# A state-space stage: one more state's product with C on GpSimd, two silu sessions instead of one, softplus in the step size's own buffer

## The chip, the cores and the metric

The kernel runs on one core of a Trainium2 chip. The metric is the device time of one execution in microseconds. Five engines matter: TensorE (PE in the profile, its weight loads PEld), VectorE (DVE), ScalarE (ACT), GpSimd (POOL) and SyncE (SP), which here only issues DMAs. Each engine works through its own queue in order; they meet at semaphores.

## What is computed

The kernel is a two-layer hybrid model: a bidirectional state-space block, expert feed-forward blocks, a recurrent block and two attention blocks. The change concerns the state-space block alone. For each direction (forward, backward), cut to what matters:

```python
xc, z  = split(x @ in_w.T)                 # 256 inner channels each
u      = silu(conv(xc) + conv_b)           # the inputs
x_dbl  = u @ xp_w.T                        # dt (8), B (16 states), C (16 states)
delta  = softplus(dt @ dtp_w.T + dtp_b)    # the step size
# for every state n of 16, along time:
h[n]   = exp(delta * A[n]) * h[n] + (delta * u) * B[n]
y      = sum_n h[n] * C[n] + u * D
out    = (y * silu(z)) @ out_w.T           # the gate
```

## The kernel before

The 8192 tokens lie in 16 tiles of T = 512 tokens; each tile is done once forward and once backward, so the stage has UNITS = 32 units q. A unit holds 128 partitions x 2 halves x 512 tokens, and runs through its NST = 16 states n. J = 16 q + n numbers all states. Everything is in the function `mamba` (from line 385), where each engine's queue is written out by hand, and where the preparation of unit q+1 (the front) is strewn between the states of unit q.

For each state:
- GpSimd, `drive` (526, its product is line 539): bu = (delta u) x B[n], 128 x 1024, into a ring of BU = 8 buffers. It waits until TensorE has summed state J-8 (line 535). The B rows come by DMA, two states at a time (line 480).
- ScalarE, `decay` (737, line 743): exp(delta A[n]) of each half into one of three PSUM banks, at most three halves ahead of the scans.
- VectorE, `scan` (806, line 811): the recurrence, two scans of 512 columns, in place in bu. Then `weigh` (814, line 817) multiplies the **previous** state by C.
- TensorE, `spread_c` (611, line 618): the C row of state n broadcast to all partitions in a single PSUM bank; it waits until VectorE's last weighing has read that bank. Then `reduce` (621, line 633): adds the weighed state J-4 to the sum in PSUM.

For the states in POOLED_C = (2, 7) (line 398) there is no broadcast: GpSimd itself weighs them (`weigh`, 541, line 548) with C rows that a DMA has spread over the partitions (line 475). It does so LATE = 3 states later, behind the product of state n+3, that is at n = 5 and n = 10.

Once a unit:
- ScalarE at n = 6 (lines 775 to 779): `silu_u` of the next unit, `silu_z` of this unit's gate, then the table for exponential and logarithm is loaded back by hand. Silu needs another table, so a session has two table loads.
- ScalarE at n = 9 to 13: takes the projections of the next unit, and makes softplus as |x|, exp(-|x|), ln(1 + ...) in the buffer `soft` and relu(x) in `pre` (724 to 735).
- GpSimd at n = 11 and 14: splits the projections into parts for TensorE (489, 501). At n = 15, after everything else: `step_size` (510): delta = pre + soft (line 518), then du = delta x u (line 524). ScalarE's first decay of the next unit waits for delta, GpSimd's next products for du.
- VectorE at n = 4: `gated` (819, line 822), the product of the finished sum of the unit before with its gate; it waits for TensorE's sums.
- TensorE at n = 0 to 12: the convolutions, projections and output of the neighbouring units, between the sums (658 to 669).

Of the kernel before, what the change touches and what calls it, by code (L numbers as in the profile page):

```python
# [10 lines left out]
ALU = mybir.AluOpType  # L11
ACT = mybir.ActivationFunctionType
# [5 lines left out]
T = 512  # L18
SEQ_T = T // S
NT = TOK // T  # L20
LEAD = 64

NST = 16
# [4 lines left out]
LN_AND_EXP = "natural_log_exp_and_others"  # L28
# [356 lines left out]
def mamba(nc, mem, X, U):  # L385
# [9 lines left out]
    BU = 8  # L395
    LATE = 3
    DECAYS = 3
    POOLED_C = (2, 7)
    b_rows = mem.scratch["b_rows"]
    with ExitStack() as ctx:  # L400
        def sb(name, shape, dt=F32):
            return ctx.enter_context(nc.sbuf_tensor("mamba_" + name, [D, *shape], dt))
# [3 lines left out]
        delta = sb("delta", [2, 2, T])  # L406
        du = sb("du", [2, 2, T])
        pre = sb("pre", [2, T])
        soft = sb("soft", [2, T])
        xdbl = sb("xdbl", [T])  # L410
        first = sb("first", [T], BF16)
        second = first
# [49 lines left out]
        @block.sync  # L462
        def _(sp):
            def fill(i):
                of_fill = NE * TOK // BLK // FILLS
                sp.dma_start(mem.scratch["pairs"].rearrange("(i k p s) c -> i p k (s c)", i=FILLS, p=128, s=QUART // 2)[i],
                             mem.empty[:, :].unsqueeze(1).to_broadcast([128, 2 * of_fill, QUART // 2 * ROW])).then_inc(mem.filled, 16)

            for q in range(UNITS):
                sp.wait_ge(work_read, position["xdbl", q, 0] + 1 + LEAD)  # L470
                sp.dma_start(b_rows[q % 2], xdbl[32:32 + 2 * NST, :]).then_inc(bc_stored, 16)
                sp.wait_ge(bc_stored, 16 * (q + 1) + LEAD)
                sp.wait_ge(weighed_pool, len(POOLED_C) * (q - 1) + LEAD)
                chosen = b_rows[q % 2, NST + POOLED_C[0]:NST + POOLED_C[1] + 1:POOLED_C[1] - POOLED_C[0], :]
                sp.dma_start(c_rows[:, q % 2, :, :], chosen.unsqueeze(0).to_broadcast([D, len(POOLED_C), T])).then_inc(c_landed[q % 2], 16)
                for c in range(CHUNKS):
                    chunk = q * CHUNKS + c
                    sp.wait_ge(bu_ready, CHUNK * (chunk - SLOTS + 1) + LEAD)
                    rows = b_rows[q % 2, c * CHUNK:(c + 1) * CHUNK, :].rearrange("n t -> (n t)")
                    sp.dma_start(b_all[:, chunk % SLOTS, :, :].rearrange("p n t -> p (n t)"),  # L480
                                 rows.unsqueeze(0).to_broadcast([D, CHUNK * T])).then_inc(b_landed[chunk % SLOTS], 16)
                if 4 <= q < 4 + FILLS:
                    fill(q - 4)

        @block.gpsimd
        def _(pool):
            nc.gpsimd.memset(xpad[:, :, :, :], 0.0).then_inc(zeroed, 1)

            def split_rest(q):
                pool.wait_ge(first_ready, q + 1 + LEAD)  # L490
                pool.sem_inc(PASSED[0], 1)
                pool.wait_ge(work_read, position["xdbl", q, 0] + 1 + LEAD)
                pool.sem_inc(PASSED[0], 1)
                if q >= 1:
                    pool.wait_ge(bu_ready, NST * (q - 1) + 12 + LEAD)
                    pool.sem_inc(PASSED[0], 1)
                nc.gpsimd.tensor_tensor(xdbl[64:128, :], xdbl[64:128, :], first[64:128, :], ALU.subtract).then_inc(rest_ready, 1)
                pool.wait_ge(rest_ready, q + 1 + LEAD)
                pool.sem_inc(PASSED[0], 1)

            def split_last(q):
                pool.wait_ge(second_ready, q + 1 + LEAD)
                pool.sem_inc(PASSED[0], 1)
                pool.wait_ge(rest_ready, q + 1 + LEAD)
                pool.sem_inc(PASSED[0], 1)
                pool.wait_ge(c_ready, C_UNIT * (q - 1) + LEAD)
                pool.sem_inc(PASSED[0], 1)
                nc.gpsimd.tensor_tensor(parts[:, q % 2, :], xdbl[:, :], second[:, :], ALU.subtract).then_inc(parts_ready, 1)

            def step_size(q):  # L510
                d = q % 2
                pool.wait_ge(soft_ready, q + 1 + LEAD)
                pool.sem_inc(PASSED[0], 1)
                pool.wait_ge(soft_step, 3 * q + 3 + LEAD)
                pool.sem_inc(PASSED[0], 1)
                pool.wait_ge(dA_ready, 2 * NST * (q - 1) + LEAD)
                pool.sem_inc(PASSED[0], 1)
                nc.gpsimd.tensor_tensor(delta[:, d, :, :], pre[:, :, :], soft[:, :, :], ALU.add).then_inc(delta_ready, 1)
                if q >= 2:
                    pool.wait_ge(work_ready, position["out", q - 2, 0] + 1 + LEAD)  # L520
                    pool.sem_inc(PASSED[0], 1)
                pool.wait_ge(delta_ready, q + 1 + LEAD)
                pool.sem_inc(PASSED[0], 1)
                nc.gpsimd.tensor_tensor(du[:, d, :, :], delta[:, d, :, :], u[:, d, :, :], ALU.mult).then_inc(du_ready, 1)

            def drive(q, n):
                J = NST * q + n
                if n == 0:
                    pool.wait_ge(du_ready, q + 1 + LEAD)
                    pool.sem_inc(PASSED[0], 1)  # L530
                if n % CHUNK == 0:
                    chunk = J // CHUNK
                    pool.wait_ge(b_landed[chunk % SLOTS], 16 * (chunk // SLOTS + 1) + LEAD)
                    pool.sem_inc(PASSED[0], 1)
                pool.wait_ge(summed, J - BU + 1 + LEAD)
                pool.sem_inc(PASSED[0], 1)
                slot, row = place(J)
                b = b_all[:, slot, row, :].unsqueeze(1).to_broadcast([D, 2, T])
                nc.gpsimd.tensor_tensor(bu[:, J % BU, :, :], du[:, q % 2, :, :], b, ALU.mult).then_inc(bu_ready, 1)  # L539

            def weigh(J):
                pool.wait_ge(scanned, 2 * J + 2 + LEAD)
                pool.sem_inc(PASSED[0], 1)
                q, n = J // NST, J % NST
                pool.wait_ge(c_landed[q % 2], 16 * (q // 2 + 1) + LEAD)
                pool.sem_inc(PASSED[0], 1)
                c = c_rows[:, q % 2, POOLED_C.index(n), :].unsqueeze(1).to_broadcast([D, 2, T])
                nc.gpsimd.tensor_tensor(bu[:, J % BU, :, :], bu[:, J % BU, :, :], c, ALU.mult).then_inc(weighed_pool, 1)

            split_rest(0)  # L550
            split_last(0)
            step_size(0)
            for q in range(UNITS):
                more = q + 1 < UNITS
                for n in range(NST):
                    J = NST * q + n
                    drive(q, n)
                    if n == 11 and more:
                        split_rest(q + 1)
                    if n == 14 and more:  # L560
                        split_last(q + 1)
                    if J >= LATE and by_pool(J - LATE):
                        weigh(J - LATE)
                    if n == 15 and more:
                        step_size(q + 1)
            for J in range(NST * UNITS - LATE, NST * UNITS):
                if by_pool(J):
                    weigh(J)
# [106 lines left out]
        def _(act):  # L675
# [47 lines left out]

            def softplus_abs(q):
                act.wait_ge(work_read, position["dt", q, 1] + 1 + LEAD)
                nc.scalar.activation(soft[:, :, :], pre[:, :, :], ACT.Abs).then_inc(soft_step, 1)

            def softplus_exp(q):
                act.wait_ge(soft_step, 3 * q + 1 + LEAD)
                nc.scalar.activation(soft[:, :, :], soft[:, :, :], ACT.Exp, scale=-1.0).then_inc(soft_step, 1)  # L730

            def softplus_ln(q):
                act.wait_ge(soft_step, 3 * q + 2 + LEAD)
                nc.scalar.activation(soft[:, :, :], soft[:, :, :], ACT.Ln, bias=mem.one, scale=1.0).then_inc(soft_step, 1)
                nc.scalar.activation(pre[:, :, :], pre[:, :, :], ACT.Relu).then_inc(soft_ready, 1)

            def decay(q, n):
# [29 lines left out]
            for q in range(UNITS):  # L767
                more = q + 1 < UNITS
                for n in range(NST):
# [2 lines left out]
                        take_gate(q, 1)  # L772
                    if more and n in (3, 5):
                        take_conv(q + 1, int(n > 3))
                    if n == 6:
                        if more:
                            silu_u(q + 1)
                        silu_z(q)
                        nc.scalar.preload_act_table_set(LN_AND_EXP)
                    if n == 10 and q >= 1:  # L780
                        out(q - 1)
# [2750 lines left out]
```

## Time and profile before

| what | us |
|---|---|
| median of 3 runs (5615.66 to 5622.42) | 5618.39 |
| the profiled execution | 5612.7 |
| its span | 5610.9 |
| TensorE busy in the span | 4795.4 |
| VectorE busy | 4215.8 |
| GpSimd busy | 3273.0 |
| ScalarE busy | 3087.8 |
| line 539, GpSimd, driven inputs, x512 | 1198.0 |
| line 811, VectorE, scans, x1024 | 1188.9 |
| line 817, VectorE, weighing, x448 | 536.0 |
| line 743, ScalarE, decays, x1024 | 682.7 |

The times of the profile are of one execution and are counted from the start of its span. The state-space stage lies between 106 us (first scan) and 1862 us (last gating product). Shares of busy time over the whole span say little of it, since the other stages have other limits.

### The profile page before, as it was taken

The page shows a single profiled execution, that of the slowest core. Times are in us where ns is not written, and L with a number is a line of the kernel's source. Part 1 is how long each engine was busy: PE and PEld are TensorE (multiplying, and loading weights), DVE is VectorE, ACT ScalarE, POOL GpSimd, SP SyncE. Part 2 cuts the span into 40 slices and gives each one's busy share as a digit, 9 for nine tenths or more (in the row PEclk, how much of TensorE's full clock was granted, in tenths as well). Part 3 has the DMA queues.
Part 4 walks back from the last instruction along what each step waited for, and adds up shares of the span by engine and source line. Part 5 has one row for each costly group of instructions (what it writes and reads, how often), then busy time and mean ns, then how long its engine had stood idle before and what let it go on. Part 6 is the DMA issues. An engine that isn't in the chain of part 4 may idle for free. (4 is left out here: it accounts for less than half of the span.)

```text
span 5610.9 us, 80167 instructions
## 1 busy us (share of the span) xinstructions
PE 4795.4 (85%) x23963; PEld 2654.9 (47%) x24074; DVE 4215.8 (75%) x6665; ACT 3087.8 (55%) x5278; POOL 3273.0 (58%) x2333
## 2 busy tenths in 40 slices
PE   5888888989888897998887999976997799975997
PEld 2333333333333353445443555544885355543885
DVE  4999999999999685047765888866885566665885
ACT  5666666666666465245644778742332577752331
POOL 5988889898988453124433444445443555646343
PEclk8999999999999999999988999977997899997997
DMA  2233433432222000100002333203663343412665
GB/s 100 90 121 115 138 127 122 130 110 87 88 88 88 0 1 22 70 0 1 1 11 66 90 89 94 70 27 105 191 196 124 92 98 97 98 29 84 192 194 179
DMA packets 226591, 508.31 MB, mean 91 GB/s; under 512 B 32656, under 2 KB 90384, under 8 KB 214544
## 3 DMA queue, kind: packets, MB, share of 16 engines
q1 hardware_dynamic: 207056, 464.92, 27.2%
q0 software_dynamic: 18176, 37.79, 1.9%
q8 instruction: 189, 3.10, 0.2%
q14 instruction: 210, 1.72, 0.1%
q10 hardware_dynamic: 960, 0.79, 0.1%
HBM read 381.73 MB, written 121.63 MB: 90 GB/s over the span
## 5 line engine op out<-in xcount | busy, mean ns | idle before, releaser
L539 POOL TENSOR_TENSOR mamba_bu<-mamba_du,mamba_b_all 128x1024 f32<-128x1024 f32 x512 | 1198.0, 2360 | 172.6 <-PE psum L633 145.6
L811 DVE TENSOR_TENSOR_SCAN mamba_bu<-psum,mamba_bu 128x512 f32<-128x512 f32 x1024 | 1188.9, 1204 | 67.0 <-POOL mamba_bu L539 33.0
L633 PE MATMUL psum<-mamba_bu,consts 128*128 128x512 f32 x2048 | 961.1, 592 | 8.1 <-issue 4.9
L743 ACT ACTIVATE psum<-mamba_delta,A 128x510 f32<-128x510 f32 x1024 | 682.7, 683 | 373.9 <-DVE mamba_bu L811 360.6
L2035 POOL DMA_INDIRECT results<-ffn_moe_y_rows,ffn_moe_row_of x312 | 302.8, 970 | 484.5 <-DVE ffn_moe_y_rows L2192 409.0
L633 PEld LDWEIGHTS psum<-mamba_bu,consts 128*128 128x128 f32 x2048 | 391.4, 191 | 343.6 <-issue 325.5
L2127 ACT ACTIVATE ffn_moe_act<-ffn_moe_act 128x512 f32<-128x512 f32 x344 | 216.8, 630 | 609.9 <-DVE ffn_moe_act L2156 609.9
L817 DVE TENSOR_TENSOR mamba_bu<-mamba_bu,psum 128x1024 f32<-128x1024 f32 x448 | 536.0, 1196 | 2.7 <-PE psum L618 0.5
L2591 POOL TENSOR_TENSOR loc_q_bd<-loc_q_max,weights_l1a 128x512 fp32r<-128x512 f32 x256 | 275.1, 1104 | 361.6 <-DVE loc_q_max L2847 357.3
L2591 POOL TENSOR_TENSOR cau_q_bd<-cau_q_max,weights_l1b 128x512 fp32r<-128x512 f32 x256 | 258.5, 1043 | 240.5 <-DVE cau_q_max L2847 170.5
L2838 DVE TENSOR_REDUCE cau_top<-psum 128x2 f32<-128x512 f32 (+1 forms) x384 | 258.4, 691 | 183.2 <-PE psum L2661 165.7
L2658 PE MATMUL psum<-consts 128*128 128x256 bf16 (+1 forms) x1024 | 273.4, 308 | 78.8 <-DVE cau_top L2838 34.3
L2838 DVE TENSOR_REDUCE loc_top<-psum 128x2 f32<-128x512 f32 (+1 forms) x384 | 261.0, 686 | 93.4 <-PE psum L2661 83.5
L2251 POOL DMA_INDIRECT pairs<-ffn_sent,ffn_slots x256 | 253.9, 992 | 131.8 <-issue 75.6
L2077 PEld LDWEIGHTS psum<-ffn_moe_w_down,ffn_moe_act 128*128 128x128 f32 x2496 | 320.3, 191 | 19.4
L2077 PE MATMUL psum<-ffn_moe_w_down,ffn_moe_act 128*128 128x128 f32 x2496 | 328.0, 275 | 0.0
L618 PE MATMUL psum<-mamba_parts,consts 128*128 128x512 bf16 x384 | 148.0, 385 | 204.9 <-DVE mamba_bu L817 204.9
L2156 DVE TENSOR_SCALAR ffn_moe_act<-psum 128x512 f32<-128x512 f32 x344 | 237.0, 689 | 109.8 <-PE psum L2046 109.7
L2755 ACT ACTIVATE psum<-consts 128x512 f32<-128x512 bf16 x508 | 305.7, 602 | 16.2
L2044 PE MATMUL psum<-ffn_moe_x,ffn_moe_w_gu 128*128 128x512 f32 x624 | 276.2, 443 | 2.9 <-DVE ffn_moe_x L2151 2.9
L2752 ACT ACTIVATE loc_powers<-psum 128x512 f32<-128x512 f32 x384 | 226.9, 592 | 89.4 <-PE psum L2687 82.4
L618 PEld LDWEIGHTS psum<-mamba_parts,consts 128*128 128x128 bf16 x448 | 43.1, 96 | 477.9 <-DVE mamba_bu L817 341.1
(444 smaller groups left out, 11259.0 us busy)
## 6 DMA issues: line engine op xcount, KB each, us to landing
mamba_b_all<-b_rows SPq DMA_DIRECT2D x256, 512.0 KB, 4.4
ffn_moe_w_gu<-gate_up_parts SPq DMA_DIRECT2D x78, 1024.0 KB, 5.3
pairs<-empty_rows SPq DMA_DIRECT2D x16, 2112.0 KB, 10.4
ffn_moe_got<-pairs SPq DMA_DIRECT2D x78, 264.0 KB, 3.0
ffn_moe_w_down<-in_l_moe SPq DMA_DIRECT2D x78, 256.0 KB, 2.7
mamba_c_rows<-b_rows SPq DMA_DIRECT2D x32, 512.0 KB
qk_rows<-loc_qk SPq DMA_DIRECT2D x16, 1024.0 KB, 8.2
ffn_moe_back<-results SPq DMA_DIRECT2D x32, 512.0 KB, 4.8
```

Source lines behind the costliest of these rows:

```text
L539: nc.gpsimd.tensor_tensor(bu[:, J % BU, :, :], du[:, q % 2, :, :], b, ALU.mult).then_inc(bu_ready, 1)
L633: last = nc.tensor.matmul(ysum[:, h, :], mem.ident, bu[:, J % BU, h, :], start=False, stop=(n == NST - 1), skip_group_check=True)
L743: nc.scalar.activation(by_seq(dA[i % DECAYS])[:, :, 1:S], by_seq(delta[:, q % 2, h, :])[:, :, 1:S], ACT.Exp, scale=mem.A[:, q % 2, h * NST ...
L811: nc.vector.tensor_tensor_scan(bu[:, J % BU, h, :], dA[i % DECAYS], bu[:, J % BU, h, :], 0.0, ALU.mult, ALU.add).then_inc(scanned, 1)
L817: nc.vector.tensor_tensor(bu[:, J % BU, :, :], bu[:, J % BU, :, :], c_bc.unsqueeze(1).to_broadcast([D, 2, T]), ALU.mult).then_inc(weighed_ ...
L2035: nc.gpsimd.indirect_dma_start(results, bass.IndirectOffsetOnAxis(row_of[:, b % RING, s:s + 1], 0), y_rows[:, b % RING, s, :], None).then_ ...
L2044: nc.tensor.matmul(to, weights[0], x[:, i % 2, 0, :], start=True, stop=False)
L2077: last = nc.tensor.matmul(mem.bank[4 + i % 2][:, s * D:(s + 1) * D], act[:, g % 4, s * 128:(s + 1) * 128], w_down[:, i % HELD, c * D:(c + ...
L2591: last = nc.gpsimd.tensor_tensor(q_bd[:, s % 2, g, :, :], q_max[:, s % 2, g, :].unsqueeze(1).to_broadcast([128, GH, 128]), w["quarter"].un ...
L2658: nc.tensor.matmul(to[:, :, c * 128:(c + 1) * 128], mem.ident16, mask.unsqueeze(1).to_broadcast([128, n, 128]), start=(m == 0), stop=False ...
L2755: nc.scalar.activation(mem.bank[T_BANK[number % 2]].rearrange("p (h q) -> p h q", h=GH), t_seeds[number + 2].unsqueeze(1).to_broadcast([12 ...
L2838: nc.vector.tensor_reduce(top[:, s % 2, MAX_ROW + g + 32 * i:MAX_ROW + g + 32 * (i + n - 1) + 1:32], mem.bank[S_BANK[number % 2]].rearrang ...
```

## The change

One more state, 12, is weighed on GpSimd; the C rows' buffer and DMA grow from two rows to three. The silu of the gate moves from n = 6 to n = 2 of the same unit, as a session of its own with its own table loads; the silu of the inputs stays at n = 6. The buffer `soft` is gone: softplus is made in the step size's own buffer `delta`, for which ScalarE waits for the readers of the unit before the last, and GpSimd adds in place.

```diff
-    POOLED_C = (2, 7)
+    POOLED_C = (2, 7, 12)
...
-        soft = sb("soft", [2, T])
...
-                chosen = b_rows[q % 2, NST + POOLED_C[0]:NST + POOLED_C[1] + 1:POOLED_C[1] - POOLED_C[0], :]
+                chosen = b_rows[q % 2, NST + POOLED_C[0]:NST + POOLED_C[-1] + 1:POOLED_C[1] - POOLED_C[0], :]
...
-                nc.gpsimd.tensor_tensor(delta[:, d, :, :], pre[:, :, :], soft[:, :, :], ALU.add).then_inc(delta_ready, 1)
+                nc.gpsimd.tensor_tensor(delta[:, d, :, :], pre[:, :, :], delta[:, d, :, :], ALU.add).then_inc(delta_ready, 1)
...
             def softplus_abs(q):
                 act.wait_ge(work_read, position["dt", q, 1] + 1 + LEAD)
-                nc.scalar.activation(soft[:, :, :], pre[:, :, :], ACT.Abs).then_inc(soft_step, 1)
+                act.wait_ge(du_ready, q - 1 + LEAD)
+                act.wait_ge(dA_ready, 2 * NST * (q - 1) + LEAD)
+                nc.scalar.activation(delta[:, q % 2, :, :], pre[:, :, :], ACT.Abs).then_inc(soft_step, 1)
...
-                    if n == 6:
-                        if more:
-                            silu_u(q + 1)
+                    if n == 2:
                         silu_z(q)
+                        nc.scalar.preload_act_table_set(LN_AND_EXP)
+                    if n == 6 and more:
+                        silu_u(q + 1)
                         nc.scalar.preload_act_table_set(LN_AND_EXP)
```

The steps exp and ln of softplus change in the same way as the first one, from `soft` to `delta`.

## Rows read from the trace of the kernel before

**Rows 1.** Table of windows, 700 to 800 us: busy us and instructions of each engine
```profile
core 0: us, PE busy (x) PEld busy (x) DVE busy (x) ACT busy (x) POOL busy (x), PEclk, DMA share, GB/s
700.00:800.00 100.00, 89.07 (x211) 36.53 (x213) 96.64 (x87) 64.26 (x94) 88.45 (x40) 1.00 0.39 129
```

**Rows 2.** Timeline of VectorE: start, us, instruction [idle before it, releaser]
```profile
106.22 4.58 DVE L811 TENSOR_TENSOR_SCAN mamba_bu<-psum,mamba_bu 128x512 f32<-128x512 f32 x4 [32.95 <-POOL mamba_bu L539]
...
173.88 1.23 DVE L822 TENSOR_TENSOR mamba_du<-psum,mamba_z 128x1024 f32<-128x1024 f32 x1 [0.50 <-PE psum L633]
...
748.56 1.19 DVE L817 TENSOR_TENSOR mamba_bu<-mamba_bu,psum 128x1024 f32<-128x1024 f32 x1
749.67 2.33 DVE L811 TENSOR_TENSOR_SCAN mamba_bu<-psum,mamba_bu 128x512 f32<-128x512 f32 x2
...
759.75 2.33 DVE L811 TENSOR_TENSOR_SCAN mamba_bu<-psum,mamba_bu 128x512 f32<-128x512 f32 x2
762.00 1.19 DVE L817 TENSOR_TENSOR mamba_bu<-mamba_bu,psum 128x1024 f32<-128x1024 f32 x1
...
769.83 4.71 DVE L811 TENSOR_TENSOR_SCAN mamba_bu<-psum,mamba_bu 128x512 f32<-128x512 f32 x4
...
1761.81 1.23 DVE L822 TENSOR_TENSOR mamba_du<-psum,mamba_z 128x1024 f32<-128x1024 f32 x1 [0.50 <-PE psum L633]
```

**Rows 3.** List of waits, 160 to 1840 us: in total, times, longest
```profile
POOL mamba_bu L539 <- PE psum L633: 143.6, 91, 3.8
...
DVE mamba_bu L811 <- ACT psum L743: 32.2, 30, 1.1
...
DVE mamba_du L822 <- PE psum L633: 14.9, 30, 0.5
```

**Rows 4.** Timeline of GpSimd, first unit and one boundary between units
```profile
103.79 13.88 POOL L539 TENSOR_TENSOR mamba_bu<-mamba_du,mamba_b_all 128x1024 f32<-128x1024 f32 x6 [0.37 <-POOL mamba_du L524]
...
732.54 2.36 POOL L539 TENSOR_TENSOR mamba_bu<-mamba_du,mamba_b_all 128x1024 f32<-128x1024 f32 x1 [0.90 <-PE psum L633]
734.86 2.35 POOL L548 TENSOR_TENSOR mamba_bu<-mamba_bu,mamba_c_rows 128x1024 f32<-128x1024 f32 x1
737.16 2.36 POOL L539 TENSOR_TENSOR mamba_bu<-mamba_du,mamba_b_all 128x1024 f32<-128x1024 f32 x1
...
749.29 2.37 POOL L539 TENSOR_TENSOR mamba_bu<-mamba_du,mamba_b_all 128x1024 f32<-128x1024 f32 x1
751.60 2.37 POOL L518 TENSOR_TENSOR mamba_delta<-mamba_pre,mamba_soft 128x1024 f32<-128x1024 f32 x1
...
756.88 11.60 POOL L539 TENSOR_TENSOR mamba_bu<-mamba_du,mamba_b_all 128x1024 f32<-128x1024 f32 x5 [0.37 <-POOL mamba_du L524]
```

**Rows 5.** Timeline of TensorE: broadcast of state 0, sum of state 2
```profile
763.34 0.38 PE L618 MATMUL psum<-mamba_parts,consts 128*128 128x512 bf16 x1 [1.34 <-DVE mamba_bu L817]
...
785.23 1.88 PE L633 MATMUL psum<-mamba_bu,consts 128*128 128x512 f32 x4
```

**Rows 6.** Timeline of ScalarE: a decay of state 2, the silu session
```profile
764.36 0.69 ACT L743 ACTIVATE psum<-mamba_delta,A 128x510 f32<-128x510 f32 x1 [1.55 <-DVE mamba_bu L811]
...
779.81 1.28 ACT L702 ACT_TABLE_LOAD   x1
781.10 1.06 ACT L702 ACTIVATE mamba_u<-mamba_u 128x1024 f32<-128x1024 f32 x1
782.07 1.04 ACT L706 ACTIVATE mamba_z<-mamba_z 128x1024 f32<-128x1024 f32 x1
783.12 1.28 ACT L779 ACT_TABLE_LOAD   x1
784.42 2.74 ACT L743 ACTIVATE psum<-mamba_delta,A 128x510 f32<-128x510 f32 x4
```

**Rows 7.** Timeline of SyncE: the C load
```profile
738.51 0.37 SPq L475 DMA_DIRECT2D mamba_c_rows<-b_rows  x1
```

**Rows 8.** DMA issues on the page: queue, count, KB each, us to landing
```profile
mamba_b_all<-b_rows SPq DMA_DIRECT2D x256, 512.0 KB, 4.4
```

More of the change, by code:

```diff
@@ L725, in softplus_abs @@
                 act.wait_ge(work_read, position["dt", q, 1] + 1 + LEAD)
-                nc.scalar.activation(soft[:, :, :], pre[:, :, :], ACT.Abs).then_inc(soft_step, 1)
+                act.wait_ge(du_ready, q - 1 + LEAD)
+                act.wait_ge(dA_ready, 2 * NST * (q - 1) + LEAD)
+                nc.scalar.activation(delta[:, q % 2, :, :], pre[:, :, :], ACT.Abs).then_inc(soft_step, 1)
             def softplus_exp(q):
                 act.wait_ge(soft_step, 3 * q + 1 + LEAD)
-                nc.scalar.activation(soft[:, :, :], soft[:, :, :], ACT.Exp, scale=-1.0).then_inc(soft_step, 1)
+                nc.scalar.activation(delta[:, q % 2, :, :], delta[:, q % 2, :, :], ACT.Exp, scale=-1.0).then_inc(soft_step, 1)
             def softplus_ln(q):
                 act.wait_ge(soft_step, 3 * q + 2 + LEAD)
-                nc.scalar.activation(soft[:, :, :], soft[:, :, :], ACT.Ln, bias=mem.one, scale=1.0).then_inc(soft_step, 1)
+                nc.scalar.activation(delta[:, q % 2, :, :], delta[:, q % 2, :, :], ACT.Ln, bias=mem.one, scale=1.0).then_inc(soft_step, 1)
                 nc.scalar.activation(pre[:, :, :], pre[:, :, :], ACT.Relu).then_inc(soft_ready, 1)
```

## The prediction

> **What bounds the kernel now.** The change touches one stage only, the state-space stage, which fills roughly the first third of the span. I read first the table of windows over it: in a stretch of 100 us VectorE is busy for 96.6, GpSimd for 88.5, TensorE for 89.1 and ScalarE for 64.3, at the full granted clock [rows 1]. VectorE looks like the bound, but GpSimd and TensorE are close behind, so the busy shares alone don't say what a microsecond taken from VectorE is worth.
>
> Next I read VectorE's own timeline. The gating product (line 822) comes once a unit. Its first occurrence starts at 173.88 and its thirtieth at 1761.81, so 29 periods take 1587.93 us: 54.76 us a unit, with next to no scatter [rows 2]. The stage is a machine with a fixed beat, and the question is which loop of waits sets the beat.
>
> Then the list of waits. VectorE waits for only two things in a unit: 32.2 / 30 = 1.07 us for ScalarE's decays and 14.9 / 30 = 0.50 us for TensorE ahead of the gating product. GpSimd waits 143.6 us for TensorE's sums, about three times a unit, 4.8 us a unit in all [rows 3]. The last is the row that matters. GpSimd makes the driven inputs b*u of state n into a ring of eight buffers, so its product n may only start when TensorE has summed state n-8 (line 535).
>
> Last, the timelines of GpSimd and TensorE beside VectorE's. They show a loop through four points; I name states by their number in a unit.
> (a) GpSimd's product of state 10 waits 0.90 us for TensorE's sum of state 2, and starts at 732.54. From there GpSimd is gapless apart from short issue gaps: the weighing of state 7, products 11 to 15, the two splits, the step size (751.60) and its product with u, then the next unit's product 0 at 756.88 [rows 4]. That is 24.34 us start to start.
> (b) The next unit's first scan needs that product. It starts at 759.75 [rows 2], 2.87 us after the product's start. In the first unit, where the scan demonstrably waited for the product, the distance is 106.22 - 103.79 = 2.43 us [rows 2, 4]. So GpSimd is ahead of VectorE at the unit's boundary by only **0.44 us**.
> (c) Behind that scan VectorE weighs state 15 (762.00) [rows 2]; this frees the single bank of broadcast C rows, and TensorE, which had waited, starts the broadcast for state 0 at 763.34 [rows 5]. From the scan to there: 3.59 us.
> (d) From 763.34 TensorE's rows follow each other without any idle bracket (sums, the next unit's convolutions, skip products, the projection) until the sum of state 2 that starts at 785.23 [rows 5]. Product 10 of this unit follows one period after 732.54, at 787.30: 23.96 us after 763.34.
> The loop sums to 24.34 + 2.43 + 3.59 + 23.96 = 54.32 us, and with the spare 0.44 to the 54.76 that were read. So today VectorE, between states 8 and 15, closes the loop, but a loop through GpSimd that is just 0.44 us shorter runs beside it.
>
> **The change part by part.**
>
> *State 12 weighed on GpSimd.* VectorE loses one product a unit, worth 749.67 - 748.56 = 1.11 us start to start [rows 2]; TensorE loses one broadcast. GpSimd gains one product. With a delay of three states it is queued at n = 15: behind product 15 and **ahead of the step size**. What stands behind it in GpSimd's queue is the step size of the next unit, its product with u and the next unit's product 0; behind these wait ScalarE's first decay and VectorE's first scan, and behind the scan, in VectorE's queue, the weighing of state 15 that TensorE waits for. Its input is no wait: at 751.60 the scans of state 12 are done, since those that start at 749.67 are state 13's [rows 2]. Its price is that of the two products of this kind that are there: 737.16 - 734.86 = 2.30 us start to start, and from product 15 to the step size it is 2.31 [rows 4]. I take 2.31. All of it lies in stretch (a), in which GpSimd never waits. The loop through GpSimd becomes 54.32 + 2.31 = 56.63 us, 1.87 us longer than today's period. VectorE's saving only makes it wait longer at the boundary.
>
> *The sessions of silu apart.* Today both silu stand in one session at n = 6: table load, u, gate, table load. It occupies ScalarE from 779.81 to 784.42, 4.61 us [rows 6], and is what VectorE waits 1.07 us for [rows 3]. Without the gate (782.07 to 783.12) it is 1.05 us shorter [rows 6], and I expect the wait to fall to about zero, with bounds of 0 and 1.07 saved a unit. This too lies on VectorE, off the GpSimd loop, since the sum of state 2 comes ahead of what it delays. The new session at n = 2 adds two loads and the gate's silu: the present session less the silu of u (781.10 to 782.07, 0.97), 4.61 - 0.97 = 3.64 us [rows 6]. ScalarE's last decay of state 2 starts at 764.36 and takes 0.69; the session would then end at 768.69 and the first decay of state 3 at 769.38. VectorE asks for it at 769.83 [rows 2, 6]. It is hidden with 0.45 us to spare, and behind that stands the 0.50 us that VectorE waits for TensorE ahead of the gating product [rows 3]. If that cover is gone, the cost is at most the 1.07 us that the longer session costs now: bounds 0 and 1.07, and I take 0, as the rows fit.
>
> The Trainium skill speaks against a second session: its page "ScalarE: Activation LUTs", section "What ACT_TABLE_LOAD costs", gives 1283 ns for the load and about 1380 ns of drain, 2.66 us for each switch. The trace shows the load (779.81 to 781.10) but no drain beside it. By that price a session of two switches and one silu would be an estimated 6.4 us and would overrun the spare time; by the rows it doesn't.
>
> *Softplus in the step size's buffer.* Same instructions and sizes. The two added waits of ScalarE ask for work of the unit before the last, long done; no cost, bounds 0 and nothing visible. The buffer that goes (4 KB a partition) pays for the third C row (4 KB).
>
> *The wider C load.* SP's queue issues it at 738.51, ahead of the next unit's B rows [rows 7]; it grows from 512 to 768 KB. A B load of 512 KB lands in 4.4 us [rows 8], so the first B rows may come some 2 us later, while product 0 stands at 756.88, 18 us behind. Hidden; without that cover 2 us a unit.
>
> **The sum.** There are 31 boundaries between 32 units: 31 x 1.87 = 58.0 us lost. In the last unit no boundary follows and VectorE keeps its 1.11 us: -1.1. Together **+57 us**. The profiled execution has 5612.7 us (span 5610.9), so 5669.7 there; the median of the three runs shown, 5618.4, lies 5.7 above it, so I forecast **5675 us**. Bounds for this case: the spare time could be read as 0.15 to 0.75 us, the products as 2.30 to 2.34, so 1.55 to 2.2 a boundary, 48 to 68 us, 47 to 67 with the last unit. With the runs' own scatter of some 4 us that is 5661 to 5690.
>
> **Rivals.**
> *Faster: GpSimd keeps up.* If GpSimd's product 0 came in time, VectorE's savings would show: 1.11 and between 0 and 1.07, some 1.5 a unit (between states 0 and 8 TensorE is as full as VectorE), 48 us, 5570. For it: GpSimd idles 4.8 us a unit, more than the 2.31 added. Against: that idle time stands at states 5, 8 and 10, ahead of the stretch that gets the new product. It decides from the point where GpSimd starts product 10 some 3.4 us earlier (2.31 + 1.5 - 0.44), and the sum of state 2 forbids that. Chance 0.08.
> *No change.* The new product falls into a gap after all, and the 0.44 us hold the rest: 5618. The rows show no such gap from 732.54 to 756.88. Chance 0.05.
> *Slower still: the session at n = 2 overruns.* The first scan of state 3 waits as the one after n = 6 does now, 1.07 us less the 0.50 of cover, or in full: 0.57 to 1.07 a unit on top, 18 to 34 us, about 5700. Against it stand 0.45 us of room. The Trainium skill's price of a switch, named above, would lead here. Chance 0.05.
>
> **How the numbers follow.** The forecast has 0.82, the rivals 0.08, 0.05 and 0.05. A range of 5655 to 5697 holds the forecast's own bounds and the lower half of the overrun, and leaves out the faster case and no change. A measurement of this kernel tells about 0.2% (11 us) from no change. Slower by over 0.2%: 0.82 + 0.05 = 0.87. Within: 0.05. Faster: 0.08.
>
> **What would show it.** Right: the gating products stand 56.6 us apart; VectorE's first scan of a unit waits for GpSimd's line 539 by 2.9 to 3.9 us (1.87 and the savings of 1.0 to 2.1), about 100 us in all; its wait for line 743 is gone; GpSimd's wait for TensorE is still there, some 4.4 us a unit; product 0 starts 26.65 us after product 10. Wrong: the period falls under 54.76 us, or VectorE's first scan waits for nothing (then stretch (a) was not what I took it for), or a wait of about 1 us appears ahead of the scans of state 3 (the session overran), or GpSimd waits for a B load.

## The result, and the profile after

The changed kernel takes **5712.7 us** (median of 4 runs, 5710.8 to 5717.8) against 5620.4 for the kernel before, measured beside it (4 runs, 5615.7 to 5624.1): a ratio of **1.0169 [1.0157, 1.0181]**, slower by 92 us where +57 was forecast. Between the two profiled executions it is 5713.2 - 5612.7 = 100.5 us.

The head of the page after: span, then each engine's busy time, share and instructions.

```profile
span 5711.4 us, 80340 instructions
...
PE 4839.4 (85%) x24042; PEld 2675.5 (47%) x24042; DVE 4182.1 (73%) x6633; ACT 3166.9 (55%) x5340; POOL 3347.5 (59%) x2365
```

VectorE is busy 33.7 us less than before (4215.8) and GpSimd 74.5 more (3273.0), as the edit says: 32 products of 1.1 and 2.3 us. The loss is not in the work but in the waits.

VectorE's timeline in the kernel after (start, us, instruction, idle before it and its releaser): the first and the thirtieth gating product, and a boundary between units; the scan at 741.66 is of state 0.

```profile
178.35 1.23 DVE L824 TENSOR_TENSOR mamba_du<-psum,mamba_z 128x1024 f32<-128x1024 f32 x1 [0.49 <-PE psum L632]
...
741.66 2.34 DVE L813 TENSOR_TENSOR_SCAN mamba_bu<-psum,mamba_bu 128x512 f32<-128x512 f32 x2 [3.25 <-POOL mamba_bu L538]
743.92 1.20 DVE L819 TENSOR_TENSOR mamba_bu<-mamba_bu,psum 128x1024 f32<-128x1024 f32 x1
...
751.92 2.33 DVE L813 TENSOR_TENSOR_SCAN mamba_bu<-psum,mamba_bu 128x512 f32<-128x512 f32 x2
...
755.58 2.34 DVE L813 TENSOR_TENSOR_SCAN mamba_bu<-psum,mamba_bu 128x512 f32<-128x512 f32 x2 [1.33 <-ACT psum L744]
...
1862.10 1.23 DVE L824 TENSOR_TENSOR mamba_du<-psum,mamba_z 128x1024 f32<-128x1024 f32 x1 [0.49 <-PE psum L632]
```

The beat is (1862.10 - 178.35) / 29 = **58.06 us**, against 54.76 before and 56.63 forecast: 31 x 3.30 - 1.1 = 101 us, the whole loss between the two profiled executions. VectorE now waits 3.25 us for state 0's product, as forecast; rows 2 had no wait there. The stage's waits after, 160 to 1900 us (in total, times, longest), answer to [rows 3]:

```profile
POOL mamba_bu L538 <- PE psum L632: 170.4, 120, 3.0
DVE mamba_bu L813 <- POOL mamba_bu L538: 98.3, 30, 3.6
DVE mamba_bu L813 <- ACT psum L744: 40.0, 30, 1.3
...
DVE mamba_du L824 <- PE psum L632: 14.9, 30, 0.5
```

GpSimd's timeline after, answering to [rows 4]: product 10, the weighing of state 7, product 11; product 15, the new weighing of state 12, step size and du; the next unit's product 0.

```profile
712.64 2.36 POOL L538 TENSOR_TENSOR mamba_bu<-mamba_du,mamba_b_all 128x1024 f32<-128x1024 f32 x1 [0.90 <-PE psum L632]
714.96 2.35 POOL L547 TENSOR_TENSOR mamba_bu<-mamba_bu,mamba_c_rows 128x1024 f32<-128x1024 f32 x1
717.26 2.35 POOL L538 TENSOR_TENSOR mamba_bu<-mamba_du,mamba_b_all 128x1024 f32<-128x1024 f32 x1
...
729.41 2.36 POOL L538 TENSOR_TENSOR mamba_bu<-mamba_du,mamba_b_all 128x1024 f32<-128x1024 f32 x1
731.73 2.34 POOL L547 TENSOR_TENSOR mamba_bu<-mamba_bu,mamba_c_rows 128x1024 f32<-128x1024 f32 x1
734.03 2.35 POOL L517 TENSOR_TENSOR mamba_delta<-mamba_pre,mamba_delta 128x1024 f32<-128x1024 f32 x1
736.56 2.36 POOL L523 TENSOR_TENSOR mamba_du<-mamba_delta,mamba_u 128x1024 f32<-128x1024 f32 x1 [0.18 <-POOL mamba_delta L517]
739.29 9.27 POOL L538 TENSOR_TENSOR mamba_bu<-mamba_du,mamba_b_all 128x1024 f32<-128x1024 f32 x4 [0.37 <-POOL mamba_du L523]
...
770.67 2.36 POOL L538 TENSOR_TENSOR mamba_bu<-mamba_du,mamba_b_all 128x1024 f32<-128x1024 f32 x1 [0.91 <-PE psum L632]
```

Stretch (a), product 10 to product 0, is 739.29 - 712.64 = 26.65 us: to the hundredth the forecast. Stretch (b) is 2.37, (c) 3.60. What is longer than forecast is **(d)**, from the broadcast of state 0 to the next product 10: 770.67 - 745.26 = 25.41 us instead of 23.96. It lies in TensorE's timeline, which answers to [rows 5]:

```profile
738.70 1.88 PE L632 MATMUL psum<-mamba_bu,consts 128*128 128x512 f32 x4
745.26 0.58 PE L617 MATMUL psum<-mamba_parts,consts 128*128 128x512 bf16 x1 [4.68 <-DVE mamba_bu L819]
745.64 3.17 PE L632 MATMUL psum<-mamba_bu,consts 128*128 128x512 f32 x4
...
768.61 1.88 PE L632 MATMUL psum<-mamba_bu,consts 128*128 128x512 f32 x4
```

From the broadcast to the sum of state 2 it takes 23.35 us; before it took 785.23 - 763.34 = 21.89 [rows 5]. The four matmuls of one sum take 3.17 us at 745.64, and 1.88 at 738.70 and 768.61. The table of windows after (columns as in [rows 1]; the granted clock is the third number from the end) shows why:

```profile
740.00:745.00 5.00, 0.57 (x2) 0.00 (x0) 3.34 (x3) 1.80 (x3) 5.00 (x3) 0.98 0.02 6
745.00:746.00 1.00, 0.74 (x2) 0.66 (x3) 1.00 (x2) 0.00 (x0) 1.00 (x1) 0.50 0.89 336
746.00:747.00 1.00, 1.00 (x2) 0.33 (x1) 1.00 (x2) 0.70 (x2) 1.00 (x2) 0.50 0.56 148
747.00:748.00 1.00, 1.00 (x2) 0.33 (x1) 1.00 (x2) 1.00 (x1) 1.00 (x1) 0.50 0.03 12
748.00:749.00 1.00, 1.00 (x3) 0.40 (x2) 1.00 (x2) 0.99 (x2) 0.57 (x2) 0.89 0.00 0
749.00:750.00 1.00, 1.00 (x4) 0.44 (x3) 1.00 (x2) 0.98 (x2) 1.00 (x1) 1.00 0.21 86
```

TensorE idles for 4.68 us behind VectorE, which waits for GpSimd, and then works for some 3 us at 0.50 of its clock, its lower level of 1.2 GHz. That happens at all 30 boundaries between 160 and 1860 us (0.50 to 0.62 over 3 us in each). Before, it idled 1.34 us there [rows 5], and the clock was 1.00 [rows 1]. So a second theory stood beside the forecast's: 1.87 us a unit are the product's place in GpSimd's queue, and **1.46 us a unit are TensorE's clock, an effect of the new wait**.

### The profile page after: what moved, and what is told of

The parts are those of the page before. It is cut to its first block and busy times, and to the rows that moved or that the text cites. A ratio compares the mean times of both kernels' runs of the same rounds, so it can differ in the third digit from the quotient of the medians.

```text
span 5711.4 us, 80340 instructions
## 1 busy us (share of the span) xinstructions
PE 4839.4 (85%) x24042; PEld 2675.5 (47%) x24042; DVE 4182.1 (73%) x6633; ACT 3166.9 (55%) x5340; POOL 3347.5 (59%) x2365
## 5 line engine op out<-in xcount | busy, mean ns | idle before, releaser
L632 PE MATMUL psum<-mamba_bu,consts 128*128 128x512 f32 x2048 | 1004.5, 615 | 0.0
L632 PEld LDWEIGHTS psum<-mamba_bu,consts 128*128 128x128 f32 x2048 | 407.8, 199 | 390.9 <-issue 378.8
L819 DVE TENSOR_TENSOR mamba_bu<-mamba_bu,psum 128x1024 f32<-128x1024 f32 x416 | 498.9, 1199 | 23.2 <-PE psum L617 21.9
L617 PE MATMUL psum<-mamba_parts,consts 128*128 128x512 bf16 x416 | 166.4, 400 | 290.1 <-DVE mamba_bu L819 290.1
```

The costliest lines, as they stand in the source:

```text
L632: last = nc.tensor.matmul(ysum[:, h, :], mem.ident, bu[:, J % BU, h, :], start=False, stop=(n == NST - 1), skip_group_check=True)
L819: nc.vector.tensor_tensor(bu[:, J % BU, :, :], bu[:, J % BU, :, :], c_bc.unsqueeze(1).to_broadcast([D, 2, T]), ALU.mult).then_inc(weighed_ ...
```

## The experiments

None of these kernels leaves out part of the computation. Comparisons are with runs of the kernel before on the same chip (5615.0 us for the first four, 5619.5 for the next four, 5616.2 for the last three).

**Each half of the change alone.**

```diff
-    POOLED_C = (2, 7, 12)
+    POOLED_C = (2, 7)
```

> The two silu sessions and softplus in the step size's buffer, with states 2 and 7 alone on GpSimd. Theory (the stage's beat is set by a loop GpSimd - VectorE - TensorE - GpSimd that is only 0.44 us shorter than the beat before, and the second session is hidden): at most 0.44 us a unit is gained, 14 us, about 5605; VectorE's wait of 1.07 us for the decay after the session goes, and a wait for GpSimd's line 538 takes its place. Rival A (the second session with its two table loads costs time, and is the part of the loss that was not forecast, 1.4 us a unit): 5618 + 43 = about 5660. Rival B (VectorE alone sets the beat): 0.5 to 1.07 us a unit gained, 5585 to 5602.

Measured: 5606.5 us, 0.9984 [0.9975, 0.9993]; beat 54.37. GpSimd's timeline in this kernel, from product 0 on:

```profile
752.51 11.62 POOL L538 TENSOR_TENSOR mamba_bu<-mamba_du,mamba_b_all 128x1024 f32<-128x1024 f32 x5 [0.37 <-POOL mamba_du L523]
```

VectorE's timeline there, the first scan:

```profile
754.98 2.33 DVE L813 TENSOR_TENSOR_SCAN mamba_bu<-psum,mamba_bu 128x512 f32<-128x512 f32 x2
```

The scan starts 2.47 us behind the product: the spare 0.44 is as good as used up, and the beat lies next to that of the GpSimd loop (54.32 by the forecast's sum). VectorE waits for no decay any more, at n = 2 or n = 6. But the named wait for line 538 did not appear. In its place VectorE waits once a unit for TensorE's broadcast, 19.8 us in 32 times, where the kernel before had none between 160 and 1840 us:

```profile
788.04 1.22 DVE L819 TENSOR_TENSOR mamba_bu<-mamba_bu,psum 128x1024 f32<-128x1024 f32 x1 [0.62 <-PE psum L617]
```

So a second loop, through VectorE and TensorE alone, is as long as the one through GpSimd to a few hundredths of a us. Which of the two sets the beat of this kernel was not tested.

```diff
-                    if n == 2:
+                    if n == 6:
+                        if more:
+                            silu_u(q + 1)
                         silu_z(q)
                         nc.scalar.preload_act_table_set(LN_AND_EXP)
-                    if n == 6 and more:
-                        silu_u(q + 1)
```

> State 12 on GpSimd and softplus in the step size's buffer, but both silu in one session at n = 6 as before. Theory (the loss is all of state 12's product: 1.87 us of waiting for GpSimd at each unit's boundary, and 1.4 us because TensorE comes out of that wait at half its clock): as the changed kernel, about 5713. Rival A (the second session is the 1.4 us): 5713 - 43 = about 5670.

Measured: 5717.2 us, 1.0178 [1.0163, 1.0194]; beat 58.02. State 12 alone makes the whole loss; the kernel above shows that two sessions, softplus in place and their waits cost nothing.

**TensorE kept busy through the wait.** The kernel after, with five matmuls (a filler) into a free bank ahead of the broadcast of state 0; what they write is overwritten unread.

```diff
+                    if n == 0 and q >= 1 and more:
+                        idle_bank = claim(("conv", q + 1, 0))
+                        for _ in range(5):
+                            nc.tensor.matmul(idle_bank, mem.ident, mem.conv_in[:, 0, 0:2, :].rearrange("p k c -> p (k c)"),
+                                             start=True, stop=True, skip_group_check=True)
```

> The changed kernel; TensorE, which waits idle for about 4.7 us at each unit's boundary, runs five matmuls into a free bank there, whose result is overwritten unread. Nothing else is touched. Theory (the idle wait costs TensorE its clock, and the first matmuls after it run at half the rate): the granted clock stays at 1.00 over the boundary, the broadcast of state 0 to the sum of state 2 take 23.6 us again instead of 25.1, the beat is the forecast 56.6 us, 1.4 us less than in the changed kernel: about 5670 to 5675. Rival C (the slow matmuls come from something else, as the wider C load or the second session): no gain, about 5713, or more if the five matmuls delay the broadcast.

Measured: 5668.1 us, 1.0091 [1.0076, 1.0107]; beat 56.56 (56.63 forecast). In its VectorE timeline the wait for GpSimd stands as it was:

```profile
727.37 2.34 DVE L818 TENSOR_TENSOR_SCAN mamba_bu<-psum,mamba_bu 128x512 f32<-128x512 f32 x2 [3.26 <-POOL mamba_bu L538]
```

In TensorE's, the filler stands in the wait, and the way from the broadcast to the sum of state 2 is 752.86 - 730.96 = 21.90 us, that of the kernel before (21.89; the 23.6 and 25.1 expected count to the sum's end):

```profile
726.11 4.45 PE L657 MATMUL psum<-conv_in,consts 128*128 128x512 f32 x10
730.96 0.38 PE L617 MATMUL psum<-mamba_parts,consts 128*128 128x512 bf16 x1 [0.40 <-DVE mamba_bu L824]
731.18 1.88 PE L632 MATMUL psum<-mamba_bu,consts 128*128 128x512 f32 x4
...
752.86 1.88 PE L632 MATMUL psum<-mamba_bu,consts 128*128 128x512 f32 x4
```

This separates the two theories. Without the fall of the clock the change costs 53 us, close to the +57 of the forecast's sum; the other 0.0078 of the ratio (44 us; by the beats, 1.50 x 31 = 46) are the clock.

**The weighing of state 12 later**, behind the next unit's product 1 (n = 12 + 5), without and with filler (two matmuls).

```diff
+            def delay(J):
+                return LATE + 2 if J % NST == 12 else LATE
...
-                    if J >= LATE and by_pool(J - LATE):
-                        weigh(J - LATE)
+                    for late in (LATE, LATE + 2):
+                        if J >= late and by_pool(J - late) and late == delay(J - late):
+                            weigh(J - late)
```

> The changed kernel with one product moved: GpSimd weighs state 12 behind the next unit's product 1 instead of behind product 15, so that the step size and product 0 stand ahead of it as before. Same work on every engine. Theory (it is the place in GpSimd's queue that costs, not the work: GpSimd has 4.8 us of waiting a unit at states 5, 8 and 10): product 0 follows product 10 by 24.3 us again, TensorE waits no longer than 1.5 us, its clock stays at 1.00, the beat is 54.3 us: 5600 to 5608, a little under before. Rival D (GpSimd has no room for a third product wherever it stands): VectorE waits for products 1 to 4 instead, by up to 2 us a unit: about 5680.

Measured: 5703.6 us, 1.0150 [1.0137, 1.0164]: missed by some 100 us. Stretch (a) is back at 24.33 us (773.39 to 797.72), as expected, but the loss hardly moved. At the boundary TensorE has three waits of 1.48, 1.25 and 2.37 us in a row, and its sum of state 12 then waits for GpSimd's late weighing. TensorE's timeline of this kernel:

```profile
737.82 0.39 PE L621 MATMUL psum<-mamba_parts,consts 128*128 128x512 bf16 x1 [1.48 <-DVE mamba_bu L823]
...
741.18 0.39 PE L621 MATMUL psum<-mamba_parts,consts 128*128 128x512 bf16 x1 [1.25 <-DVE mamba_bu L823]
...
745.66 0.59 PE L621 MATMUL psum<-mamba_parts,consts 128*128 128x512 bf16 x1 [2.37 <-DVE mamba_bu L823]
746.70 3.78 PE L636 MATMUL psum<-mamba_bu,consts 128*128 128x512 f32 x4 [0.45 <-POOL mamba_bu L547]
```

Its table of windows, columns as in [rows 1]:

```profile
745.50:752.50 7.00, 6.39 (x8) 2.63 (x9) 5.71 (x6) 5.61 (x6) 7.00 (x4) 0.51 0.23 75
```

The clock fell here too, for 7 us.

> State 12 weighed behind the next unit's product 1 (as in the run that moved it alone, 5704), with two matmuls into a free bank ahead of the broadcast of state 0. Theory: what that run lost is TensorE's clock (0.51 of full from 745.5 to 752.5 in its trace) and a wait of TensorE's sum of state 12 for GpSimd; with the clock kept only the second is left. From product 10 to product 0 24.3 us, 7.0 to the end of the late weighing, 23.75 from the sum of state 12 to the next product 10: a beat of 55.1 us, about 5628. Rival: the clock is not it, and the time stays near 5700.

Measured: 5626.8 us, 1.0017 [1.0007, 1.0026]; beat 55.2, clock 1.00. As the clock theory said: two idle matmuls a unit are worth 0.0133 of the ratio, 75 us. Out of its place in stretch (a), and without the fall of the clock, the third state loses almost nothing against the kernel before. Beside the kernel that leaves it out (0.9984) it still loses 0.0033, some 19 us: it doesn't gain there either.

**Other states on GpSimd.** First (2, 12), the edit below; then (1, 4, 12) with state 12 as late as above, its C rows in two DMAs, without and with one filler matmul; then (1, 4).

```diff
-    POOLED_C = (2, 7, 12)
+    POOLED_C = (2, 12)
```

> The changed kernel with states 2 and 12 alone on GpSimd (7 goes back to VectorE). Between product 10 and the next unit's product 0 stands one weighing, as before the change. Theory (the length of that stretch sets the loop): 24.3 us from product 10 to product 0 again, a beat of about 54.3 to 54.4 us, 5600 to 5610, VectorE waiting for product 0 by about 0.5 to 1 us. Rival E (it is the weighing of state 12 ahead of the step size that hurts, not the sum of the stretch): 2.3 us a unit later as in the changed kernel, over 5670.

Measured: 5715.6 us, 1.0174 [1.0157, 1.0191]; beat 58.1. This missed the forecast's loop: I had counted GpSimd's gapless stretch from product 10, so taking the weighing of state 7 out of it should have made room for state 12. The time is that of rival E. TensorE's clock fell here as in the changed kernel, behind a wait of 4.08 us. Its GpSimd timeline, products 10 and 11:

```profile
773.61 2.36 POOL L538 TENSOR_TENSOR mamba_bu<-mamba_du,mamba_b_all 128x1024 f32<-128x1024 f32 x1 [0.91 <-PE psum L632]
778.12 2.36 POOL L538 TENSOR_TENSOR mamba_bu<-mamba_du,mamba_b_all 128x1024 f32<-128x1024 f32 x1 [2.15 <-PE psum L632]
```

Where the weighing stood, GpSimd now waits 2.15 us for TensorE's sum of state 3. The weighing of state 7 had lain in a wait. The stretch that counts begins at **product 11**: 22.03 us to product 0 after the change (717.26 to 739.29), 756.88 - 737.16 = 19.72 before [rows 4], and 22.01 here.

> The changed kernel with other states on GpSimd: 1 and 4, which are weighed at n = 4 and n = 7, just ahead of GpSimd's waits for TensorE at products 5 and 8, and 12, weighed behind the next unit's product 1. Between product 10 and the next unit's product 0 no weighing is left, so the loop through GpSimd falls to about 22 + 2.4 + 3.6 + 23.8 = 51.8 us and VectorE sets the beat: 54.76 less 0.97 (state 12) and about 0.5 (the shorter session) = 53.3 us. Theory, if TensorE keeps its clock: 5618 - 1.45 x 32 = about 5571. If TensorE falls to half its clock at the boundary as in the run that moved state 12 alone: 1.4 to 3.4 us a unit more, 5615 to 5680. Rival D (a third product never fits GpSimd): over 5650 with GpSimd's waits for TensorE gone.

> As the run before (states 1, 4 and a late 12 on GpSimd), with one matmul of 0.86 us into a free bank ahead of the broadcast of state 0, whose result is overwritten unread. Theory: the granted clock stays at 1.00 and the beat is 53.3 us: about 5571, whatever the run without it gives; if that one keeps its clock by itself, the same time as that one. If the matmul delays the broadcast: up to 0.9 us a unit more, 5600.

Measured: 5625.2 us, 1.0011 [1.0001, 1.0020], and 5623.3, 1.0004 [0.9995, 1.0014]. The beat is 54.86 in both, except that four of 29 units of the first, the one without filler, take 56.55: there TensorE's clock fell to 0.50. With the filler it is 1.00 in all of them. Both missed the gain that I expected, for the same reason: with the filler too product 11 waits 2.15 us for the sum of state 3, product 0 follows 19.7 us after it, as before, and TensorE's sum of state 12 waits 0.67 us for the late weighing.

> The changed kernel with states 1 and 4 alone on GpSimd and nothing reordered: the control of the run before. Theory: 19.72 from product 11 to product 0, 2.43 to the scan, 3.59 to the broadcast of state 0, 28.37 to product 11: a beat of 54.1 us, 5618 - 0.65 x 31 = about 5598. If the reordering is what gains in the run before, this one lies about 20 us above it.

Measured: 5618.4 us, 1.0003 [0.9993, 1.0013]. Missed. GpSimd has room here (the first scan starts 3.23 us after its product), but VectorE, without a weighing between two scans, asks for decays sooner. Its timeline behind the two sessions:

```profile
721.28 2.34 DVE L813 TENSOR_TENSOR_SCAN mamba_bu<-psum,mamba_bu 128x512 f32<-128x512 f32 x2 [0.72 <-ACT psum L744]
...
736.02 2.34 DVE L813 TENSOR_TENSOR_SCAN mamba_bu<-psum,mamba_bu 128x512 f32<-128x512 f32 x2 [1.21 <-ACT psum L744]
```

The sessions are hidden with (2, 7), not with (1, 4).

**The sums of early states brought forward**: TensorE's output projection moved from n = 6 to n = 10, the dt projections to n = 8 and 9, the gate's to n = 12 and 13, with states (1, 4), and with (1, 4) and a late 13. ScalarE's taking of the output moves with it, from n = 10 to n = 12.

```diff
-                    if n == 6 and q >= 1:
+                    if n == 10 and q >= 1:
...
-                        if n in (7, 8):
-                            project_dt(q + 1, n - 7)
-                        if n in (11, 12):
-                            project_gate(q + 1, n - 11)
+                        if n in (8, 9):
+                            project_dt(q + 1, n - 8)
+                        if n in (12, 13):
+                            project_gate(q + 1, n - 12)
```

> The same reordered queue of TensorE with states 1 and 4 alone on GpSimd, none late. Theory: the loop through GpSimd is 52.0 us, VectorE with 14 weighings has 53.5 of its own and sets the beat: 5618 - 1.25 x 32 = about 5578. If a third state on GpSimd is worth nothing even here, the same time as the run with three.

> States 1, 4 and 13 on GpSimd (13 weighed behind the next unit's product 1, whose sum TensorE wants only at n = 1), both silu sessions as in the changed kernel, and TensorE's queue reordered: the output projection of the unit before (2.57 us) goes from n = 6, ahead of the sum of state 3, to n = 10, where TensorE has idle time; the two dt projections and the two gate projections move one state back. Theory as corrected by the last runs (GpSimd runs gapless for 19.72 us from product 11 to the next unit's product 0, and product 11 waits for TensorE's sum of state 3): with that sum 2.1 us earlier the loop falls to about 52.0 us, VectorE's own work with 13 weighings is about 52.4, so a beat of 52.4 and 5618 - 2.3 x 32 = about 5545. With a fall of TensorE's clock at the boundary 1.4 us a unit more, 5590. If TensorE's chain is not what holds GpSimd: about as the run with 1, 4 and a late 12, 5625.

Measured: 5643.8 us, 1.0049 [1.0032, 1.0065], and 5671.8, 1.0095 [1.0073, 1.0118]. Both missed by far. GpSimd's timeline of the second:

```profile
768.77 2.36 POOL L540 TENSOR_TENSOR mamba_bu<-mamba_du,mamba_b_all 128x1024 f32<-128x1024 f32 x1 [1.00 <-PE psum L638]
...
773.28 2.36 POOL L540 TENSOR_TENSOR mamba_bu<-mamba_du,mamba_b_all 128x1024 f32<-128x1024 f32 x1 [1.03 <-PE psum L638]
776.41 2.36 POOL L519 TENSOR_TENSOR mamba_delta<-mamba_pre,mamba_delta 128x1024 f32<-128x1024 f32 x1 [0.77 <-PE psum L598]
```

The waits moved from the early products to those behind product 11, and to the step size, which now waits for the later projection. In the second kernel TensorE's clock also fell, in 18 of 29 units; those take 57.3 to 57.6 us, the others 55.7. In the first it fell in two of 29, and the others take 55.7 too. Such a fall, in its table of windows with columns as in [rows 1]:

```profile
730.00:735.00 5.00, 4.73 (x8) 2.14 (x9) 4.90 (x6) 3.66 (x4) 5.00 (x3) 0.66 0.31 100
```

So about 1.6 us x 16 = 26 us, almost all by which the second is slower than the first (28 us), goes with the clock. All this was read from the traces; no filler was put into these two, and what sets their 55.7 was not tested.

Of all kernels of this section only the first (split sessions, states 2 and 7) is faster than the kernel before, by 0.16%: it keeps all of the change except state 12.

## Why the prediction missed

- **The loop through GpSimd: right.** The third product costs 2.31 us ahead of the hand-over, 26.65 us from product 10 to product 0, and VectorE waits 3.28 us a unit for it (98.3 us in all; 2.9 to 3.9 and about 100 forecast). With the clock held up, the beat is 56.56 us where 56.63 was forecast.
- **The failed step is (d)**, "23.96 us after 763.34", taken over unchanged from the kernel before. It measured 25.41. I named the broadcast that waits behind VectorE, and so TensorE's longer idle time, but not what that does to TensorE itself: half clock for the next 3 us, on the path to the sum that product 10 waits for. 1.45 us x 31 = 45 us is the term that the sum lacked; by the kernel with the filler it is worth 44 us. The range reached to 5697 for another reason, the overrun of the session, and didn't hold it.
- **The anchor of stretch (a)** was named wrongly: it is product 11, by the sum of state 3. Before and after the change the weighing of state 7 fills the time between the two, so the price came out the same; the kernel with states 2 and 12 showed the difference.
- **Rival "GpSimd keeps up": excluded.** GpSimd waits more for TensorE than before (170.4 us against 143.6 [rows 3]; 5.7 us a unit, 4.4 forecast, 4.2 in the kernel with the filler), and none of it in the stretch that got the product. For the same reason "no change" is out: the product met no gap.
- **Rival "the session at n = 2 overruns": excluded**, though its 5700 was nearest in size. The scan of state 3 at 751.92 has no idle time before it, and state 12 without the second session loses as much. ScalarE's timeline after, the session:

```profile
746.28 0.69 ACT L744 ACTIVATE psum<-mamba_delta,A 128x510 f32<-128x510 f32 x1 [1.55 <-DVE mamba_bu L813]
746.99 1.28 ACT L705 ACT_TABLE_LOAD   x1
748.28 1.06 ACT L705 ACTIVATE mamba_z<-mamba_z 128x1024 f32<-128x1024 f32 x1
749.36 1.28 ACT L778 ACT_TABLE_LOAD   x1
750.65 1.30 ACT L744 ACTIVATE psum<-mamba_delta,A 128x510 f32<-128x510 f32 x2
```

It takes 750.65 - 746.99 = 3.66 us (3.64 forecast), and the next decays are done about when the scan of state 3 asks. A table load is 1.28 us and the next instruction follows 1.29 to 1.30 behind it. The Trainium skill's figure of 2.66 us a switch ("ScalarE: Activation LUTs", section "What ACT_TABLE_LOAD costs") doesn't show here: its load does, its drain doesn't.
- **"Its wait for line 743 is gone": half right.** The wait behind n = 6 is gone. A new one of 1.33 us stands ahead of state 4, where ScalarE waits for a convolution on the slowed TensorE. In the filler kernel it is not there, so it came with the clock.
- **Softplus in place and the wider C load: free**, as forecast; the kernel that has softplus in place without the wider load gains, and the one with both and the filler lies within 4 us of the sum. The load alone was not tested.

## What to carry to other kernels

Price a new wait also on the engine that goes idle behind it: here the product's place in the queue cost 1.80 us a unit with the clock held up, and the fall of TensorE's clock behind the wait another 1.50. An unread filler in the wait tells the two apart. An instruction is free where its engine waits anyway and costs its full time between a late input and a hand-over, so look for the last wait ahead of the hand-over before choosing its place in the queue. Where three engines stand close to the beat, moving work moved the wait: of eight kernels with other places for GpSimd's products with C, none was faster than before.

## What the runs showed of the hardware

In the changed kernel TensorE's clock fell to its lower level once a unit, in the middle of a full stage: to 0.50 for some 3 us, behind waits of 1.48, 1.25 and 4.68 us with one broadcast and one sum between them. With state 12 late it fell to 0.51 for 7 us, behind 1.48, 1.25 and 2.37 us. Before, the last of these waits was 1.34 us [rows 5], and the clock stayed at 1.00. In between it was uneven. With states 1, 4 and a late 12 and no filler, the last wait was 1.62 to 1.66 us in units with and without a fall, and it fell in four of 29. In the slower of the two reordered kernels it fell behind 1.94 and 2.92 us and stayed at 1.00 behind 1.94 and 2.94, and it fell in 18 of 29. Matmuls whose result nobody reads, put into the wait, won back 44 and 75 us.

The Trainium skill's page "TensorE: Matmul & The Clock Gate", section "HAM oscillation — how this bites in real kernels", tells of a kernel in which each wait of TensorE for data makes the next tile start at the lower clock. The trace of the changed kernel agrees (0.50 behind 4.68 us), with VectorE in the place of the DMA; in the two uneven kernels not each wait did.
